# Attention and mixer on one core: the query projection and three engines' queues put in another order

## The chip, the cores and the metric

The kernel runs on one core of a Trainium2 chip. The core has TensorE (matmuls, PE in the views), VectorE (DVE), ScalarE (ACT), GpSimd (POOL) and the queue of SyncE (SP), which here only issues transfers. Each engine takes its instructions in the order of its own program, and they meet through semaphores. The metric is the device time of one execution in microseconds; lower is better.

## The reference

The program adds to x the causal attention of its layer norm, and then runs a second part (feed-forward, a gated state-space block, feed-forward). The change touches the attention only. For 8 batch rows of 512 tokens and 1024 features, with 32 query heads of 32 and one shared key and value head:

```python
q = (x @ wq_w.T + wq_b).reshape(b, t, H, HD)
k1 = k[:, :, 0, :]
v1 = v[:, :, 0, :]
scores = jnp.einsum('bqhd,bkd->bhqk', q, k1) / jnp.sqrt(jnp.float32(HD))
scores = jnp.where(causal, scores, -jnp.inf)
weights = jax.nn.softmax(scores, axis=-1)
attn = jnp.einsum('bhqk,bkd->bqhd', weights, v1)
return attn @ wo_w.T + wo_b
```

## The kernel before

The attention works in groups of four heads: 8 groups for each of 8 batch rows, 64 groups in all. A group's query projection, `q_part`, has eight chunks c = 0 to 7 of three matmuls each (high by high, high by low, low by high parts); the last one raises `q_ready`. ScalarE copies the product with its bias into `q_hi` (`q_high`), VectorE writes the rest into `q_lo` (`q_low`). SyncE's `stack` copies both into one of two buffers of `q_stack`; it waits until the group that used the buffer two groups earlier has had its last `turned_scores`.

A score matrix is computed twice. `scores(G, u)`, 11 units u, has query positions on the partitions; VectorE's `tops` takes each row's maximum (`top`). `tops_turned` transposes the maxima, ScalarE's `copy_rows` and SyncE's `shift` put them into `q_stack` as one more row, and `turned_scores(G, u)`, again 11 units, gives the scores less the maximum, keys on the partitions. ScalarE's `exps` makes `pt` of each, GpSimd's `cut` zeroes what the mask forbids in each of four blocks k, and `weigh_first` (k = 0) and `weigh_rest` (k = 1, 2, 3) multiply by the values and by ones. VectorE inverts (`invert`) and multiplies (`divide`), ScalarE and GpSimd write the result as `at_hi` and `at_lo` (`finish_high`, `finish_low`), and after eight groups `output` applies the last weight.

The groups are a software pipeline, written out by hand. In step M an engine works on turned scores of group M, scores of M+1, the projection of M+2, `weigh_rest` and the division of M-1, and SyncE loads `wq` of group M+3. The two score kinds alternate on TensorE, one unit of each per u, in two banks each: scores unit n waits for the maximum of unit n-2, turned unit n for the exponential of unit n-2. `load_wq(M+3)` waits for `q_ready` of M+2, as it overwrites that group's weights.

Four kinds of step matter. Steps M of remainder 0 to 5 by 8 have the projection inside the step; there are 48 that also have a group M in them. They are called ordinary here. A step of remainder 6 (for M+2 a new batch row, `next_row`) has the layer norm, the transposes, keys and values of the new row, and the whole projection at its end. A step of remainder 7 is the late one: there the projection starts only at u = 1. At the end of a step of remainder 0 the eight halves of `output` of the row before follow.

What the change touches lies in four places, each a loop over STEPS: GpSimd's (lines 278 to 298), ScalarE's (347 to 379), VectorE's (455 to 501) and TensorE's (628 to 666).

Of the kernel before, what the change touches and what calls it, by code (L numbers as in the profile page):

```python
# [14 lines left out]
def attention_program(nc, x, wq_t, wkv_t, wo_t, bq, bkv, kv_scale, bo, ident, ident_b, causal_b, wq_split, x1):  # L15
# [3 lines left out]
    TILES, CH = T // P, D // P  # L19
    GROUPS, GH = D // P, P // HEAD  # L20
# [14 lines left out]
    with ExitStack() as ctx:  # L35
# [130 lines left out]
        def next_row(M):  # L166
            return (M + 2) // GROUPS if (M + 2) % GROUPS == 0 and M + 2 < NG else None
# [6 lines left out]
        def inside(G):  # L174
            return 0 <= G < NG

        with nc.Block(no_gpsimd_drain=True) as block:
# [75 lines left out]
            @block.gpsimd  # L253
            def _(pool):
                def inv_sqrt(b, t):
                    n = TILES * b + t
                    pool.wait_ge(mv_done, n + 1)
                    nc.gpsimd.tensor_scalar(var_eps[:, t % 2:t % 2 + 1], mean_var[:, t % 2, 1:2], EPS, None, ALU.add).then_inc(eps_done, 1)
                    pool.wait_ge(eps_done, n + 1)
                    nc.gpsimd.tensor_tensor(inv_std[:, t % 2:t % 2 + 1], var_eps[:, t % 2:t % 2 + 1], neg_half[:, :],  # L260
                                            ALU.pow).then_inc(std_done, 1)

                def cut(G, k):
                    pool.wait_ge(exp_done, U * G + (4, 8, 10, 11)[k])
                    diagonal = pt[k][:, :, 0:P]
                    nc.gpsimd.affine_select(diagonal, diagonal, [[0, GH], [1, P]], ALU.is_ge, 0.0, base=0,  # L266
                                            channel_multiplier=-1).then_inc(sel_done, 1)

                def finish_low(G):
                    pool.wait_ge(ohi_done, G + 1)  # L270
                    c = G % GROUPS
                    nc.gpsimd.tensor_tensor(at_lo[:, c, :], att[:, :], at_hi[:, c, :].bitcast(F32), ALU.subtract).then_inc(olo_done, 1)  # L272

                def add_bias(b, t):
                    pool.wait_ge(xr_in[t % 2], r_load(b, t) * DMA)
                    nc.gpsimd.tensor_tensor(xr[:, t % 2, :], xr[:, t % 2, :], bo_rows[:, :], ALU.add).then_inc(r_bias, 1)

                for M in STEPS:
                    if M == -2:
                        inv_sqrt(0, 0)  # L280
                        inv_sqrt(0, 1)
                    if (b := next_row(M)) is not None:
                        inv_sqrt(b, 2)
                    if inside(M):
                        cut(M, 0)
                    if inside(M - 1):
                        finish_low(M - 1)
                    if b is not None:
                        inv_sqrt(b, 3)
                    if inside(M):  # L290
                        for k in range(1, TILES):
                            cut(M, k)
                    if M % GROUPS == 5 and inside(M + GROUPS):
                        inv_sqrt(M // GROUPS + 1, 0)
                        inv_sqrt(M // GROUPS + 1, 1)
                    if (b := last_row(M)) is not None:
                        for t in range(TILES):
                            add_bias(b, t)

            @block.scalar  # L300
            def _(act):
# [45 lines left out]
                for M in STEPS:  # L347
                    b = next_row(M)
                    if inside(M):
                        copy_rows(M)  # L350
                    if b is not None:
                        x_high(b, 0)
                    if inside(M):
                        exps(M, (0, 1))
                    if b is not None:
                        x_high(b, 1)
                    if inside(M):
                        exps(M, (2, 3))
                    if inside(M):
                        exps(M, (4, 5))  # L360
                    if b is not None:
                        x_high(b, 2)
                    early = b is None and M % GROUPS != GROUPS - 1
                    if early and inside(M + 2):
                        q_high(M + 2)
                    if inside(M):
                        exps(M, (6,))
                    if inside(M - 1):
                        finish_high(M - 1)
                    if inside(M):  # L370
                        exps(M, (7, 8))
                    if b is None and not early and inside(M + 2):
                        q_high(M + 2)
                    if inside(M):
                        exps(M, (9, 10))
                    if b is not None:
                        x_high(b, 3)
                        kv_out(b)
                        q_high(M + 2)

            @block.vector
            def _(dve):
# [72 lines left out]
                for M in STEPS:  # L455
                    b = next_row(M)
                    if M == -2:
                        for t in range(2):
                            moments(0, t)
                            normalise(0, t)  # L460
                    if b is not None:
                        x_low(b, 0)
                    for part in range(TILES):
                        if inside(M + 1):
                            tops(M + 1, ((0, 1), (2,), (3,), (4,))[part])
                        if inside(M - 1):
                            invert(M - 1, part)
                        if b is not None and part == 1:
                            x_low(b, 1)
                            moments(b, 2)  # L470
                    if inside(M + 1):
                        tops(M + 1, (5,))
                    if inside(M - 1):
                        divide(M - 1)
                    if b is not None:
                        normalise(b, 2)
                        moments(b, 3)
                    early = b is None and M % GROUPS != GROUPS - 1
                    if early and inside(M + 2):
                        q_low(M + 2)  # L480
                    if inside(M + 1):
                        tops(M + 1, (6, 7))
                    if b is not None:
                        x_low(b, 2)
                        normalise(b, 3)
                    if inside(M + 1):
                        tops(M + 1, (8, 9))
                    if b is None and not early and inside(M + 2):
                        q_low(M + 2)
                    if inside(M + 1):  # L490
                        tops(M + 1, (10,))
                    if b is not None:
                        x_low(b, 3)
                        kv_in(b)
                        q_low(M + 2)
                    if M % GROUPS == 5 and inside(M + GROUPS):
                        for t in range(2):
                            moments(M // GROUPS + 1, t)
                            normalise(M // GROUPS + 1, t)
                    if (b := last_row(M)) is not None:  # L500
                        add_residual(b)

            @block.tensor
            def _(pe):
# [123 lines left out]
                for M in STEPS:  # L628
                    b = next_row(M)
                    project = b is None and inside(M + 2)  # L630
                    late = M % GROUPS == GROUPS - 1
                    if project and not late:
                        q_part(M + 2, (0,))
                    if inside(M):
                        tops_turned(M)
                    if project and not late:
                        q_part(M + 2, (1, 2))
                    if b is not None:
                        transposes(b, 0)
# [5 lines left out]
                    for u in range(U):  # L645
                        if inside(M):
                            turned_scores(M, u)
                        if u + 2 < U and inside(M + 1):
                            scores(M + 1, u + 2)
                        if u == 1 and b is not None:  # L650
                            transposes(b, 1)
                        if project and not late and u < 5:
                            q_part(M + 2, (u + 3,))
                        if project and late and 1 <= u <= CH:
                            q_part(M + 2, (u - 1,))
                        if u == 5 and inside(M):
                            weigh_first(M)
                        if u == 5 and b is not None:
                            transposes(b, 2)
# [846 lines left out]
```

## Time and profile before

| | us |
|---|---|
| median of 3 runs | 3945.88 (3942.47 to 3951.83) |
| the profiled execution | 3945.88 |
| its span, first to last instruction | 3944.2 |
| PE busy | 3167.6 (80%) |
| DVE busy | 1835.1 (47%) |
| ACT busy | 886.0 (22%) |
| POOL busy | 816.1 (21%) |
| PE busy from 0 to 2150 us (set-up and attention) | 1716.05 |
| mean granted TensorE clock | 0.871 |

1.7 us of the profiled execution lie outside its span. The attention takes the first 2.2 ms. PE's 20% of idle time is a mean over stages; the rows below show where in a step it lies. Matmuls overlap, so the distance between the starts of two rows tells more than the duration of one.

### The profile page before, as it was taken

What the parts mean: (1) busy time and instruction counts of PE and PEld (TensorE: products, weight loads), DVE (VectorE), ACT (ScalarE), POOL (GpSimd) and SP (SyncE); (2) the same over time, 40 slices, a digit from 0 to 9 for tenths busy, and PEclk for the clock granted to TensorE, in tenths of its full rate; (3) what the DMA queues carried; (4) which work ended last, traced back from release to release, by engine and by line L of the source; (5) the groups of instructions that cost most, each with busy time, mean ns of one, the idle gap of its engine ahead of it and who ended that gap; (6) DMA issues with size and microseconds to landing.
All of it is one profiled execution on the core that took longest, in us unless ns stands there. A gap on an engine that the chain in (4) does not pass through costs nothing. (4 is left out here: it accounts for less than half of the span.)

```text
span 3944.2 us, 42257 instructions
## 1 busy us (share of the span) xinstructions
PE 3167.6 (80%) x16896; PEld 2380.2 (60%) x16896; DVE 1835.1 (47%) x3009; ACT 886.0 (22%) x1620; POOL 816.1 (21%) x1011
## 2 busy tenths in 40 slices
PE   0787978879888798798888778878787878787868
PEld 0565656657566576465665366757575757666656
DVE  4354352443533435435243236555564656564633
ACT  3132221321322213213122013121212122121221
POOL 0011111111111111121112033223232323232311
PEclk9888989979889899897887778988888889898878
DMA  6343233333433334333321400000001010101000
GB/s 214 75 92 72 81 71 90 91 69 81 95 78 79 78 81 97 67 89 78 89 68 44 149 22 22 17 27 11 33 6 38 6 38 6 38 3 41 1 22 22
DMA packets 98086, 234.62 MB, mean 59 GB/s; under 512 B 11962, under 2 KB 31546, under 8 KB 97890
## 3 DMA queue, kind: packets, MB, share of 16 engines
q1 hardware_dynamic: 93376, 228.72, 22.5%
q10 hardware_dynamic: 4514, 3.16, 0.3%
q8 instruction: 139, 2.28, 0.3%
q14 instruction: 57, 0.47, 0.0%
HBM read 139.04 MB, written 41.94 MB: 46 GB/s over the span
## 5 line engine op out<-in xcount | busy, mean ns | idle before, releaser
L414 DVE TENSOR_REDUCE top<-ps_attn 128x1 f32<-128x512 f32 (+3 forms) x704 | 425.4, 624 | 648.6 <-PE ps_attn L568 648.2
L324 ACT ACTIVATE pt<-ps_attn 128x512 f32<-128x512 f32 (+1 forms) x704 | 383.3, 559 | 969.0 <-PE ps_attn L590 967.9
L565 PE MATMUL ps_attn<-k_stack,q_stack 96*128 96x512 f32 (+3 forms) x1024 | 339.4, 389 | 233.1 <-DMA q_stack<-q_lo 173.8
L1250 PE MATMUL ps_mixer<-m_w_hi,m_xt_hi 128*128 128x512 f32 x1024 | 428.2, 418 | 77.3 <-DVE m_xt_lo L1089 77.3
L1251 PE MATMUL ps_mixer<-m_w_hi,m_xt_lo 128*128 128x512 f32 x1024 | 414.9, 405 | 0.0
L1252 PE MATMUL ps_mixer<-m_w_lo,m_xt_hi 128*128 128x512 f32 x1024 | 413.6, 404 | 0.0
L266 POOL TENSOR_SCALAR_AFFINE_SELECT pt<-pt 128x512 f32<-128x512 f32 x256 | 159.7, 634 | 1161.4 <-ACT pt L324 1160.5
L565 PEld LDWEIGHTS ps_attn<-k_stack,q_stack 96*128 96x128 f32 x1024 | 199.2, 215 | 310.3 <-DMA q_stack<-q_lo 185.3
L590 PE MATMUL ps_attn<-q_stack,k_stack 97*128 97x512 f32 (+3 forms) x1024 | 312.4, 368 | 6.1 <-DMA q_stack<-top_rows 5.0
L507 PE MATMUL ps_attn<-xn_hi,wq_hi 128*128 128x512 f32 x512 | 250.2, 489 | 60.3 <-DMA wq_lo<-wq_split 53.2
L1250 PEld LDWEIGHTS ps_mixer<-m_w_hi,m_xt_hi 128*128 128x128 f32 x1024 | 202.6, 198 | 130.4 <-DVE m_xt_lo L1089 87.7
L423 DVE RECIPROCAL att<-ps_attn 128x128 f32<-128x128 f32 x256 | 241.2, 944 | 16.9 <-PE ps_attn L598 16.9
L590 PEld LDWEIGHTS ps_attn<-q_stack,k_stack 97*128 97x128 f32 x1024 | 193.3, 213 | 86.2 <-issue 48.8
L1089 DVE TENSOR_TENSOR m_xt_lo<-ps_mixer,m_xt_hi 128x512 fp32r<-128x512 f32 x192 | 125.7, 686 | 233.4 <-ACT m_xt_hi L1001 233.2
L1252 PEld LDWEIGHTS ps_mixer<-m_w_lo,m_xt_hi 128*128 128x128 f32 x1024 | 201.8, 197 | 44.7
L1251 PEld LDWEIGHTS ps_mixer<-m_w_hi,m_xt_lo 128*128 128x128 f32 x1024 | 203.0, 198 | 42.4 <-issue 1.9
L508 PE MATMUL ps_attn<-xn_hi,wq_lo 128*128 128x512 f32 x512 | 223.4, 436 | 0.0
L509 PE MATMUL ps_attn<-xn_lo,wq_hi 128*128 128x512 f32 x512 | 222.2, 434 | 0.0
L598 PE MATMUL ps_attn<-pt,v_sb 128*32 128x512 f32 (+3 forms) x2048 | 203.0, 470 | 4.9 <-POOL pt L266 3.6
L507 PE MATMUL ps_attn<-wo_hi,at_hi 128*128 128x512 f32 x512 | 201.2, 393 | 6.2 <-POOL at_lo L272 6.2
L508 PE MATMUL ps_attn<-wo_hi,at_lo 128*128 128x512 f32 x512 | 200.6, 392 | 0.0
L509 PE MATMUL ps_attn<-wo_lo,at_hi 128*128 128x512 f32 x512 | 200.4, 391 | 0.0
(193 smaller groups left out, 5269.5 us busy)
## 6 DMA issues: line engine op xcount, KB each, us to landing
xr<-in_a_x SPq DMA_DIRECT2D x64, 512.0 KB, 4.6
wq_hi<-wq_split SPq DMA_DIRECT2D x64, 512.0 KB, 3.6
wq_lo<-wq_split SPq DMA_DIRECT2D x64, 512.0 KB, 4.6
q_stack<-q_hi SPq DMA_DIRECT2D x128, 256.0 KB, 5.6
q_stack<-q_lo SPq DMA_DIRECT2D x64, 256.0 KB, 6.8
x<-xr SPq DMA_DIRECT2D x32, 512.0 KB, 2.6
m_xs<-x SPq DMA_DIRECT2D x32, 512.0 KB
out<-m_xs SPq DMA_DIRECT2D x32, 512.0 KB
```

Of the source, the lines that this page charges most:

```text
L324: nc.scalar.activation(pt[k][:, heads[0]:heads[0] + len(heads), :].rearrange("p j t -> p (j t)"), ps[:, ST0 + n % 2, 0:width * len(heads)] ...
L414: nc.vector.tensor_reduce(out, ps[:, S0 + n % 2, 0:width * len(heads)].rearrange("p (j k) -> p j k", k=width), AX.X, ALU.max).then_inc(s_u ...
L423: nc.vector.reciprocal(att[:, cols], ps[:, DEN, cols]).then_inc(inv_done, 1)
L507: nc.tensor.matmul(out, a_hi, b_hi, start=first, stop=False)
L508: nc.tensor.matmul(out, a_lo, b_hi, start=False, stop=False)
L509: return nc.tensor.matmul(out, a_hi, b_lo, start=False, stop=last)
L565: nc.tensor.matmul(bank[:, m * width:(m + 1) * width], q_stack[0:KROWS, G % 2, j, i * P:(i + 1) * P], k_stack[0:KROWS, b % 2, 0:width], st ...
L590: mm = nc.tensor.matmul(ps[:, ST0 + n % 2, m * width:(m + 1) * width], k_stack[:, b % 2, k * P:(k + 1) * P], q_stack[:, G % 2, j, k * P:T] ...
L598: mm = nc.tensor.matmul(ps[j * HEAD:(j + 1) * HEAD, bank, k * P:T], side, pt[k][:, j, :], start=(k == 0), stop=(k == TILES - 1))
L1250: nc.tensor.matmul(out, a_hi, b_hi, start=first, stop=False)
L1251: nc.tensor.matmul(out, a_lo, b_hi, start=False, stop=False)
L1252: return nc.tensor.matmul(out, a_hi, b_lo, start=False, stop=last)
```

## The change

In GpSimd's loop the cuts of blocks 1 to 3 go from the end of their step to the start of the next, and the cut of block 0 goes ahead of `inv_sqrt(b, 2)`. On ScalarE `finish_high` goes ahead of unit 6 of the exponentials; `q_high` goes from before unit 6 (or after unit 8 in the late step) to after unit 7. On VectorE `q_low` goes from before the maxima of units 6 and 7 (or after unit 9 in the late step) to after them. On TensorE chunks 6 and 7 of the projection go from u = 3 and 4 to u = 4 and 6, and the late step gets the same places as the ordinary ones.

```diff
@@ GpSimd
+                    if inside(M - 1):
+                        for k in range(1, TILES):
+                            cut(M - 1, k)
+                    if inside(M):
+                        cut(M, 0)
                     if (b := next_row(M)) is not None:
                         inv_sqrt(b, 2)
-                    if inside(M):
-                        cut(M, 0)
                     if inside(M - 1):
                         finish_low(M - 1)
                     if b is not None:
                         inv_sqrt(b, 3)
-                    if inside(M):
-                        for k in range(1, TILES):
-                            cut(M, k)
@@ ScalarE
-                    early = b is None and M % GROUPS != GROUPS - 1
-                    if early and inside(M + 2):
-                        q_high(M + 2)
-                    if inside(M):
-                        exps(M, (6,))
                     if inside(M - 1):
                         finish_high(M - 1)
                     if inside(M):
-                        exps(M, (7, 8))
-                    if b is None and not early and inside(M + 2):
+                        exps(M, (6, 7))
+                    if b is None and inside(M + 2):
                         q_high(M + 2)
                     if inside(M):
-                        exps(M, (9, 10))
+                        exps(M, (8, 9, 10))
@@ VectorE
-                    early = b is None and M % GROUPS != GROUPS - 1
-                    if early and inside(M + 2):
-                        q_low(M + 2)
                     if inside(M + 1):
                         tops(M + 1, (6, 7))
...
-                    if inside(M + 1):
-                        tops(M + 1, (8, 9))
-                    if b is None and not early and inside(M + 2):
+                    if b is None and inside(M + 2):
                         q_low(M + 2)
                     if inside(M + 1):
-                        tops(M + 1, (10,))
+                        tops(M + 1, (8, 9, 10))
@@ TensorE
-                    late = M % GROUPS == GROUPS - 1
-                    if project and not late:
+                    if project:
                         q_part(M + 2, (0,))
                     if inside(M):
                         tops_turned(M)
-                    if project and not late:
+                    if project:
                         q_part(M + 2, (1, 2))
...
-                        if project and not late and u < 5:
-                            q_part(M + 2, (u + 3,))
-                        if project and late and 1 <= u <= CH:
-                            q_part(M + 2, (u - 1,))
+                        if project and u in (0, 1, 2, 4, 6):
+                            q_part(M + 2, ({0: 3, 1: 4, 2: 5, 4: 6, 6: 7}[u],))
```

VectorE in an ordinary step, from the division (att) to the last maximum. The maxima of units 6 and 7 are 128x1, those of 8 and 9 are 128x2, that of unit 10 is 128x4. Before:

```order
L427 TENSOR_TENSOR att<-ps_attn,att 128x512
L433 SCALAR_TENSOR_TENSOR q_lo<-ps_attn,bq_sb,q_hi 128x512
L414 TENSOR_REDUCE top<-ps_attn 128x1 x2
L414 TENSOR_REDUCE top<-ps_attn 128x2 x2
L414 TENSOR_REDUCE top<-ps_attn 128x4
```

and after:

```order
L422 TENSOR_TENSOR att<-ps_attn,att 128x512
L409 TENSOR_REDUCE top<-ps_attn 128x1 x2
L428 SCALAR_TENSOR_TENSOR q_lo<-ps_attn,bq_sb,q_hi 128x512
L409 TENSOR_REDUCE top<-ps_attn 128x2 x2
L409 TENSOR_REDUCE top<-ps_attn 128x4
```

The instruction that writes q_lo has moved from before the maxima of units 6 and 7 to before those of units 8 and 9.

ScalarE in late steps and ordinary ones alike, from the first exponentials to the next copy of the maxima, after the change (units 0 to 3 are 128x512, 4 to 7 are 128x384, 8 to 10 are 128x512 again):

```order
L324 ACTIVATE pt<-ps_attn 128x512 x4
L324 ACTIVATE pt<-ps_attn 128x384 x2
L338 CAST at_hi<-att 128x512
L324 ACTIVATE pt<-ps_attn 128x384 x2
L331 ACTIVATE q_hi<-ps_attn,bq_sb 128x512
L324 ACTIVATE pt<-ps_attn 128x512 x3
```

The copy into q_hi stands behind unit 7; in the ordinary steps before it stood between units 5 and 6, and at_hi between units 6 and 7.

GpSimd at the end of a step of remainder 5 and the start of the next. Here var_eps and inv_std are the inverse deviations of tiles 0 and 1, then 2, of the new row. Before:

```order
L266 AFFINE_SELECT pt<-pt 128x4x128 x2
L266 AFFINE_SELECT pt<-pt 128x512
L258 TENSOR_SCALAR var_eps<-mean_var 128x1
L260 TENSOR_TENSOR inv_std<-var_eps,neg_half 128x1
L258 TENSOR_SCALAR var_eps<-mean_var 128x1
L260 TENSOR_TENSOR inv_std<-var_eps,neg_half 128x1
```

and after:

```order
L258 TENSOR_SCALAR var_eps<-mean_var 128x1
L260 TENSOR_TENSOR inv_std<-var_eps,neg_half 128x1
L258 TENSOR_SCALAR var_eps<-mean_var 128x1
L260 TENSOR_TENSOR inv_std<-var_eps,neg_half 128x1
L266 AFFINE_SELECT pt<-pt 128x4x128 x2
L266 AFFINE_SELECT pt<-pt 128x512
```

The cuts of blocks 1 to 3 now stand behind the first two deviations of the new row.

## Rows read from the trace of the kernel before

**Rows 1.** Waits of all engines: us in total, times, longest us.

```profile
PE ps_attn L565 <- DMA q_stack<-q_lo: 173.8, 43, 11.1
```

**Rows 2.** Timeline, end of one ordinary step to the next: start us, us, engine, line.

```profile
706.85 0.79 PE L590 MATMUL ps_attn<-q_stack,k_stack 97*128 97x256 f32 x6
...
707.74 1.21 SPq L216 DMA_DIRECT2D q_stack<-q_hi  x2
...
715.90 0.50 PE L565 MATMUL ps_attn<-k_stack,q_stack 96*128 96x512 f32 x1 [3.29 <-DMA q_stack<-q_lo]
```

**Rows 3.** Timeline, second half of the step that follows.

```profile
723.55 0.68 DVE L427 TENSOR_TENSOR att<-ps_attn,att 128x512 f32<-128x512 f32 x1
...
723.79 0.45 PE L507 MATMUL ps_attn<-xn_hi,wq_hi 128*128 128x512 f32 x1
...
724.54 0.34 PE L590 MATMUL ps_attn<-q_stack,k_stack 97*128 97x384 f32 x1
...
725.05 1.07 PE L598 MATMUL ps_attn<-pt,v_sb 128*32 128x512 f32 x8
...
725.31 0.68 ACT L331 ACTIVATE q_hi<-ps_attn,bq_sb 128x512 fp32r<-128x512 f32 x1
...
726.02 0.75 DVE L433 SCALAR_TENSOR_TENSOR q_lo<-ps_attn,bq_sb,q_hi 128x512 fp32r<-128x512 f32 x1 [1.79 <-ACT q_hi L331]
...
726.90 0.45 PE L590 MATMUL ps_attn<-q_stack,k_stack 97*128 97x384 f32 x1
727.29 0.50 PE L565 MATMUL ps_attn<-k_stack,q_stack 96*128 96x256 f32 x2
...
727.75 0.34 PE L590 MATMUL ps_attn<-q_stack,k_stack 97*128 97x384 f32 x1
...
727.95 1.29 DVE L414 TENSOR_REDUCE top<-ps_attn 128x2 f32<-128x512 f32 x2 [0.25 <-PE ps_attn L568]
...
728.28 1.05 ACT L324 ACTIVATE pt<-ps_attn 128x384 f32<-128x384 f32 x2
...
728.70 0.66 PE L565 MATMUL ps_attn<-k_stack,q_stack 96*128 96x128 f32 x4
...
729.48 0.79 PE L590 MATMUL ps_attn<-q_stack,k_stack 97*128 97x256 f32 x6
```

**Rows 4.** Timeline, a step of remainder 0, around its first weighing.

```profile
638.56 0.67 DVE L427 TENSOR_TENSOR att<-ps_attn,att 128x512 f32<-128x512 f32 x1
...
639.69 1.07 PE L598 MATMUL ps_attn<-pt,v_sb 128*32 128x512 f32 x8
```

**Rows 5.** Timeline, a late step from the weights' issue on, and the next step's start.

```profile
589.66 0.43 SPq L207 DMA_DIRECT2D wq_lo<-wq_split  x1
...
601.39 0.80 PE L565 MATMUL ps_attn<-k_stack,q_stack 96*128 96x512 f32 x1 [8.31 <-DMA q_stack<-q_lo]
...
617.69 0.80 PE L590 MATMUL ps_attn<-q_stack,k_stack 97*128 97x256 f32 x6
...
618.25 0.43 SPq L207 DMA_DIRECT2D wq_lo<-wq_split  x1
...
624.90 0.79 PE L507 MATMUL ps_attn<-xn_hi,wq_hi 128*128 128x512 f32 x1 [6.42 <-DMA wq_lo<-wq_split]
...
631.40 0.51 PE L565 MATMUL ps_attn<-k_stack,q_stack 96*128 96x512 f32 x1
```

**Rows 6.** Timeline, end of a step of remainder 5, and the step of remainder 6.

```profile
800.95 1.22 POOL L266 TENSOR_SCALAR_AFFINE_SELECT pt<-pt 128x512 f32<-128x512 f32 x2 [0.28 <-ACT pt L324]
...
805.88 0.57 POOL L260 TENSOR_TENSOR inv_std<-var_eps,neg_half 128x1 f32<-128x1 f32 x1
...
806.01 1.51 PE L598 MATMUL ps_attn<-pt,v_sb 128*32 128x384 f32 x8
...
829.92 1.04 DVE L395 TENSOR_SCALAR xr<-xr,mean_var,inv_std 128x1024 f32<-128x1024 f32 x1 [2.46 <-POOL inv_std L260]
```

**Rows 7.** Windows: start:end, length, busy us of PE, PEld, DVE, ACT, POOL; granted clock, DMA share, GB/s.

```profile
632.94:645.00 12.06, 12.06 (x71) 9.12 (x72) 9.93 (x16) 6.33 (x12) 2.50 (x3) 1.00 0.26 87
...
716.00:719.50 3.50, 3.50 (x11) 2.65 (x12) 3.00 (x5) 0.60 (x1) 0.00 (x0) 0.59 0.00 0
```

## The prediction

> **What bounds the kernel now.** I read the page first, then the waits, then the timeline of whole steps, then windows for the clock. The attention is bound by a loop that runs through TensorE and one transfer, not by TensorE alone. The waits put 173.8 us of idle PE time, 43 times, on the stack of the queries [rows 1]. The timeline shows why: `stack(M+2)` may start only when the last turned scores of step M are done, at 707.64 (706.85 + 0.79); it is issued at 707.74, and the first scores of the next step start at 715.90, after 3.29 us of idle PE [rows 2]. From the last turned scores to the next first scores is thus 8.26 us whatever is queued there, as long as it is shorter. Chunks 0 to 2, the turned maxima and the weighing of the group before fill some 5 us of it. So a step costs 8.26 us plus the time from the first scores to the last turned scores, 715.90 to 730.27, 14.4 us. What the change does to that second part is what counts, and it counts once in each ordinary step, also where `output` follows, since PE then waits inside the part.
>
> **Ordinary steps, the main term.** One chunk costs 0.75 us of PE (723.79 to 724.54) [rows 3]. Chunk 6 stays ahead of the first weighing; chunk 7 leaves from there. The weighing then starts at 725.05 - 0.75 = 724.30, just behind the division it also needs (723.55 + 0.68 = 724.23), takes 1.85 us as before (725.05 to 726.90), so that turned unit 6 starts at 726.15. Its maxima of units 6 and 7 are no longer behind `q_low`, which is a gain: before, VectorE stood 1.79 us in front of `q_low` [rows 3], and scores 8 waited with it.
>
> Now the other side. Turned 6 takes 0.2, scores 8 0.46 (727.29 to 727.75), chunk 7 0.75: turned unit 7 starts at 727.56. Its exponential starts 0.53 later (727.75 to 728.28) and takes 0.53 (half of 1.05): 728.62. `q_high` stands directly behind it and takes 0.68: 729.30. `q_low` follows, 0.70 until the next can start: 730.00. Only then comes the maximum of unit 8, half of 1.29: 730.65. Scores 10 share a bank with unit 8 and wait for it. Behind scores 10 stand turned 9 and 10: 0.78 (728.70 to 729.48) and 0.79, so the last turned scores end at 732.22 against 730.27 before: +1.95 us. Between turned 7 and scores 10 PE has only turned 7, scores 9 and turned 8, some 1.1 us, and idles 2 us. The pair `q_high`, `q_low` was hidden before by the first weighing (1.85 us) that stood behind chunk 7; its cover is gone, and what is late next is the maximum of unit 8. In a step without the slow clock at its start the division is the cap: it ends at 639.23, 0.46 us before the weighing at 639.69 [rows 4], so only 0.46 of the 0.75 us is saved and the loss is 2.2 us. I take 2.0 us, times 48 steps: **+96 us**. The bounds: if nothing were saved before the weighing, 1.95 + 0.75 = 2.7 us; if half of the chain from chunk 7 to the maximum of unit 8 (3.1 us) overlapped work in a way I don't see, about 0.4 us.
>
> **The weights' load.** It is issued at `q_ready`, now near 727.7 (last issue 0.4 later). With the stack beside it, which slows both, 6.65 us from the last issue are shown (618.25 to 624.90) [rows 5]: by that chunk 0 of the next step would start at 734.7 at the latest, 2.5 us behind the last turned scores. That lies within the 3.29 us that PE would idle anyway [rows 2]: nothing. If the stack is in turn held up behind the end of the weights, it is at most 1 us in each of the 32 steps in which it sets the next start. I take nothing for it; the upper end is 30 us.
>
> **Late steps.** There are 7 with a group in them. Before, PE idles 8.31 us for the stack, then does all eight chunks inside the step (601.39 to 618.49, 17.1 us), and because `q_ready` comes at its end, the next step's chunk 0 waits 6.42 us for the weights; first scores to first scores is 601.39 to 631.40, 30.0 us [rows 5]. Now chunks 0 to 2 stand ahead, where PE idled. They wait for weights just issued, so the pattern of rows 5 (weights issued 618.25, first scores 631.40, 13.15 us) moves to this step: issued at 589.66, scores at 602.81, 1.4 us later than now. The part behind it is that of an ordinary step, 14.4 + 2.0, less the slow clock at its start, worth 1.4 us (below): 15.0 us; and the gap to the next step is 8.26 us as elsewhere. That gives 1.4 + 15.0 + 8.3 = 24.7 us against 30.0, but the step after it, now at full clock from its start [rows 7], will begin at the slow one like the others, which costs it 1.4: net -3.9 us; I take **-3.5 x 7 = -25 us**, bounds -5.5 and -1. The same change in the step before group 0, where nothing else runs: -2 us.
>
> **GpSimd.** In steps of remainder 5 (7 of them followed by a new row) the cuts of blocks 1 to 3 ended at 802.17; now they follow the second deviation, which ends at 806.45, and need 1.9 us, while `weigh_rest` started at 806.01 and waits for all of them [rows 6]. It starts near 808.4: +2.4 us, not covered, as PE ran on without a wait there: **+17 us**. In steps of remainder 0 the cuts go behind the four bias additions, but `output`, eight halves of 24 matmuls, stands between them and `weigh_rest`: nothing. `inv_sqrt(b, 2)` behind the cut of block 0: the cut is ready before the moments are, nothing. `finish_high` ahead of one exponential: `finish_low` and so `inv_sqrt(b, 3)`, for which VectorE waits 2.46 us [rows 6], come 0.5 us sooner, 7 times: **-3.5 us**.
>
> **Sum.** 96 - 25 - 2 + 17 - 3.5 = +82.5 us on the profiled execution, 3945.88 us, which is also the median of the runs: 4028.4, rounded to **4028 us**.
>
> **Rivals.** *The moved chunk pays (faster).* Chunk 7 leaves the stretch in which PE is the bound for one in which it waited on maxima. For it: VectorE's 1.79 us in front of `q_low` vanish, and PE reaches the weighing 0.46 to 0.75 us sooner [rows 3, 4]. It decides if chunk 7 to the maximum of unit 8 took less than the 1.1 us of PE work beside it; the rows say 3.1. It would give -0.6 x 48 = -29, with the other terms (-13.5) -42: 3903 us. Chance 0.10.
>
> *The chain overlaps in part.* If ScalarE and VectorE get to the pair early enough that only about 0.4 us of the 2 us is left: +19 - 13.5, 3951 us, within the measurement or little above. Chance 0.08.
>
> *The clock falls for longer.* Behind the 3.29 us wait the granted clock is 0.59 (1.2 GHz for most of that stretch) from 716.0 to 719.5 [rows 7]; 3.5 us at 0.59 hold the work of 2.1 us at full clock, so a stretch costs 1.4 us. A step of remainder 0, with no such wait ahead, goes its whole length at 1.00, 2.4 GHz [rows 7]. The new wait of 2 us inside the step and one for the weights thin PE's work. If each ordinary step gets one more such slow stretch where it counts, it is 1.4 x 48 = +67 us on top: 4095 us. Against it: the slow stretch would often fall into the gap that the stack covers. Chance 0.12. The Trainium skill, "TensorE: Matmul & The Clock Gate", section "HAM oscillation — how this bites in real kernels", describes this case: tiles whose matmuls each follow a transfer wait begin at half rate every time. The trace agrees for the waits of 3.29 us; no row shows it for 2 us of idle time within work.
>
> **How the numbers follow.** My forecast has 0.70. Its own range is 3985 to 4065: 1.2 to 2.7 us for the main term. The 8-in-10 range is 3975 to 4090, reaching into the clock rival and the lower end of the main term. A measurement of this kernel can't tell 0.2%, 8 us, from nothing: faster 0.10, same 0.05, slower 0.85.
>
> **What the profile after would show.** Right: in an ordinary step `q_lo` is followed, not preceded, by the wait for scores 10; PE waits on the maxima about 2 us in each, 48 times, some 90 us in all; VectorE's wait in front of `q_lo` grows to 3 us or more; the late step's 8.31 us for the stack is gone and a wait for the weights of 6 us stands before chunk 0 there, while the one in the next step is under 2.5 us; `weigh_rest` waits on GpSimd in 7 steps; the second part of the program is unchanged. Wrong: the first scores to the last turned scores at 14.4 us or less, or a slow clock in a second place of each step.

## The result, and the profile after

The changed kernel takes 4063.12 us (median of 4 runs, 4055.42 to 4073.06) against 3944.18 (3940.03 to 3951.83) of the kernel before: a ratio of 1.0301 with a 95% interval of 1.0273 to 1.0328, +119 us where +82.5 was forecast. The profiled execution took 4055.45 us. The sign is the one forecast. The time lies in the forecast's own range, 2 us under its upper end, and several terms of the sum were not of the size forecast.

Page of the changed kernel, its span and first section:

```profile
span 4053.7 us, 42257 instructions
## 1 busy us (share of the span) xinstructions
PE 3232.0 (80%) x16896; PEld 2404.1 (59%) x16896; DVE 1824.1 (45%) x3009; ACT 884.8 (22%) x1620; POOL 820.8 (20%) x1011
```

The instructions are the same in number; the difference is in waits and in the clock. Waits of the changed kernel (who, for whom: us in total, times, longest):

```profile
DVE q_lo L428 <- ACT q_hi L331: 216.7, 56, 4.0
...
PE ps_attn L555 <- DVE top L409: 169.1, 157, 3.2
...
PE ps_attn L497 <- DMA wq_lo<-wq_split: 78.9, 40, 7.0
...
PE ps_attn L555 <- DMA q_stack<-q_lo: 42.5, 40, 2.7
...
PE ps_attn L588 <- POOL pt L266: 22.2, 10, 2.7
```

The two of them that have grown for PE, in the kernel before:

```profile
PE ps_attn L565 <- DVE top L414: 57.7, 41, 3.9
...
PE ps_attn L507 <- DMA wq_lo<-wq_split: 53.2, 11, 7.5
```

PE's wait for the stack, 173.8 us before [rows 1], is 42.5 now. That looks like a gain, and is not one: PE now waits 169.1 us for VectorE's maxima, where it was 57.7, and 78.9 us for the weights, where it was 53.2. One ordinary step of the changed kernel (timeline: start us, us, engine, line), second half, through the gap to the next step's first scores:

```profile
776.23 0.45 PE L580 MATMUL ps_attn<-q_stack,k_stack 97*128 97x384 f32 x1
...
777.56 0.34 PE L580 MATMUL ps_attn<-q_stack,k_stack 97*128 97x384 f32 x1
...
777.75 0.33 SPq L207 DMA_DIRECT2D wq_hi<-wq_split  x1
...
778.12 0.43 SPq L207 DMA_DIRECT2D wq_lo<-wq_split  x1
...
778.32 0.68 ACT L331 ACTIVATE q_hi<-ps_attn,bq_sb 128x512 fp32r<-128x512 f32 x1
...
779.04 0.75 DVE L428 SCALAR_TENSOR_TENSOR q_lo<-ps_attn,bq_sb,q_hi 128x512 fp32r<-128x512 f32 x1 [4.00 <-ACT q_hi L331]
779.71 1.28 DVE L409 TENSOR_REDUCE top<-ps_attn 128x2 f32<-128x512 f32 x2
780.45 0.67 PE L555 MATMUL ps_attn<-k_stack,q_stack 96*128 96x128 f32 x4 [1.95 <-DVE top L409]
...
781.23 0.99 PE L580 MATMUL ps_attn<-q_stack,k_stack 97*128 97x256 f32 x6
...
782.29 1.21 SPq L216 DMA_DIRECT2D q_stack<-q_hi  x2
...
782.96 0.79 PE L497 MATMUL ps_attn<-xn_hi,wq_hi 128*128 128x512 f32 x1 [0.75 <-DMA wq_lo<-wq_split]
...
790.60 0.50 PE L555 MATMUL ps_attn<-k_stack,q_stack 96*128 96x512 f32 x1
```

This answers to [rows 2, 3]. Turned unit 7 starts at 777.56, behind chunk 7; the copy into q_hi comes behind its exponential, q_lo behind that after 4.00 us of idle VectorE (1.79 before), then the maximum of unit 8, and scores 10 after 1.95 us of idle PE. From turned unit 6 to scores 10 it takes 4.22 us; before it took 728.70 - 726.90 = 1.80.

Steps differ, so I took, for every step of both traces, the distances between the starts of such rows, and of each the median over the steps of one remainder by 8. F is the first scores, W the first weighing, E the end of the last turned scores; F to E is called the step part below, and E to the next F the gap:

| remainder | F to E before, after | turned 0 to W | turned 6 to scores 10 | E to next F | whole step before, after | difference |
|---|---|---|---|---|---|---|
| 0 | 13.59, 18.59 | 6.77, 7.64 | 1.80, 4.22 | 49.62, 50.59 | 63.10, 69.20 | +6.10 |
| 1 | 13.12, 15.62 | 7.23, 7.23 | 1.71, 4.21 | 8.16, 8.16 | 21.33, 23.78 | +2.45 |
| 2 | 14.66, 15.63 | 8.53, 7.23 | 1.80, 4.22 | 8.19, 8.22 | 22.77, 23.93 | +1.16 |
| 3 | 15.13, 15.63 | 8.74, 7.24 | 1.80, 4.21 | 8.14, 8.17 | 23.31, 23.80 | +0.49 |
| 4 | 15.67, 15.64 | 9.09, 7.23 | 1.80, 4.22 | 8.00, 9.35 | 23.72, 24.99 | +1.27 |
| 5 | 15.72, 17.16 | 9.14, 7.86 | 1.80, 4.21 | 9.08, 12.23 | 24.71, 29.35 | +4.64 |
| 6 | 24.33, 22.83 | | 5.75, 5.42 | 26.49, 30.67 | 50.55, 53.42 | +2.87 |
| 7 | 17.10, 16.28 | 8.91, 7.23 | 2.79, 4.21 | 13.01, 8.26 | 30.48, 24.76 | -5.72 |

The differences add up to 13.3 us for eight steps, about 106 us for 64. That is nearly all of the growth of the attention (first turned scores to last: 1990.1 us before, 2099.2 after). Ahead of group 0, 5.4 us were gained. The second part of the program, whose code is the same, took 1805.2 us in the one profile and 1811.0 in the other; in the profiles of the runs below it takes 1795 to 1809, so a difference of this size says nothing.

Every ordinary step loses 2.4 us between turned unit 6 and scores 10. Steps of remainder 2 to 5 get 1.3 to 1.9 us of it back ahead of the weighing: before, the slow clock behind the stack's wait lay there [rows 7]; now it mostly lies in the gap. Remainders 3 to 5 get 0.6 us more back between the first scores and the first turned scores (1.33 to 1.34 before, 0.74 to 0.75 after). In seven of the eight steps of remainder 1 the granted clock was 1.00 in the step part before, and there the whole 2.5 us is lost. Windows of the changed kernel (start:end, length, busy us of PE, PEld, DVE, ACT, POOL, granted clock, DMA share, GB/s):

```profile
782.20:787.30 5.10, 4.35 (x11) 2.92 (x10) 0.00 (x0) 0.90 (x3) 1.23 (x2) 0.50 0.83 126
...
871.00:877.00 6.00, 5.61 (x13) 4.50 (x14) 0.33 (x1) 0.00 (x0) 0.00 (x0) 0.50 0.00 0
```

and of the kernel before:

```profile
837.00:843.00 6.00, 5.43 (x24) 4.52 (x25) 0.52 (x1) 0.00 (x0) 0.00 (x0) 1.00 0.00 0
```

The first is the gap behind an ordinary step. PE, which has just idled 1.95 us, does the next step's chunks there at 0.50, 1.2 GHz. In remainders 1 to 3 that costs nothing, since the stack holds the next scores anyway: the gap is 8.16 to 8.22 us, as before. The weights and the slow clock use up the time in which PE used to idle. In remainder 4 the gap grew by 1.35 us; there SyncE issues two loads of x between the weights and the stack, and no run tests whether they are the cause. The other two windows are the same work, the keys' and values' projection in a step of remainder 6, once at 0.50 and once at 1.00: 13 matmuls against 24 in 6 us. There nothing covers it: from its first to its last matmul the projection took 5.3 to 5.4 us in all seven steps before, and 7.3 to 8.1 after. In the median that is 2.0 of the 4.2 us by which the gap behind that step grew. The rest stands behind the projection (last matmul of it to the next first scores 17.96 us before, 20.23 after), where the late step's chunk 0 now waits for its weights; with the late step alone changed it is 20.07.

GpSimd in the step behind one of remainder 5, timeline of the changed kernel:

```profile
836.99 0.57 POOL L260 TENSOR_TENSOR inv_std<-var_eps,neg_half 128x1 f32<-128x1 f32 x1
...
837.51 2.26 POOL L266 TENSOR_SCALAR_AFFINE_SELECT pt<-pt 128x512 f32<-128x512 f32 x3
...
839.83 1.51 PE L588 MATMUL ps_attn<-pt,v_sb 128*32 128x384 f32 x8 [2.65 <-POOL pt L266]
```

The three cuts stand behind the second deviation and the weighing waits 2.65 us for them, where PE ran on before [rows 6].

### The profile page after: what moved, and what is told of

The parts are those of the page before. It is cut to its first block and busy times, and to the rows that moved or that the text cites. A ratio compares the mean times of both kernels' runs of the same rounds, so it can differ in the third digit from the quotient of the medians.

```text
span 4053.7 us, 42257 instructions
## 1 busy us (share of the span) xinstructions
PE 3232.0 (80%) x16896; PEld 2404.1 (59%) x16896; DVE 1824.1 (45%) x3009; ACT 884.8 (22%) x1620; POOL 820.8 (20%) x1011
## 5 line engine op out<-in xcount | busy, mean ns | idle before, releaser
L555 PE MATMUL ps_attn<-k_stack,q_stack 96*128 96x512 f32 (+3 forms) x1024 | 320.2, 372 | 214.1 <-DVE top L409 169.1
L555 PEld LDWEIGHTS ps_attn<-k_stack,q_stack 96*128 96x128 f32 x1024 | 188.2, 202 | 304.4 <-DVE top L409 229.6
L497 PE MATMUL ps_attn<-xn_hi,wq_hi 128*128 128x512 f32 x512 | 266.9, 521 | 86.2 <-DMA wq_lo<-wq_split 78.9
L498 PE MATMUL ps_attn<-xn_hi,wq_lo 128*128 128x512 f32 x512 | 236.1, 461 | 0.0
L499 PE MATMUL ps_attn<-xn_lo,wq_hi 128*128 128x512 f32 x512 | 234.5, 458 | 0.0
```

The lines of the kernel that those rows point to most:

```text
L497: nc.tensor.matmul(out, a_hi, b_hi, start=first, stop=False)
L498: nc.tensor.matmul(out, a_lo, b_hi, start=False, stop=False)
L499: return nc.tensor.matmul(out, a_hi, b_lo, start=False, stop=last)
L555: nc.tensor.matmul(bank[:, m * width:(m + 1) * width], q_stack[0:KROWS, G % 2, j, i * P:(i + 1) * P], k_stack[0:KROWS, b % 2, 0:width], st ...
```

## Experiments

The table gives for each run the ratio to runs of the kernel before on the same chip. The kernel before varies between chips (medians 3957.45 and 3946.14), so the ratios are compared.

| run | median us | before beside it | ratio, 95% interval |
|---|---|---|---|
| the change | 4063.12 | 3944.18 | 1.0301 (1.0273 to 1.0328) |
| chunks 6 and 7 back | 4066.01 | 3957.45 | 1.0283 (1.0255 to 1.0311) |
| the pair later | 4025.44 | 3957.45 | 1.0166 (1.0137 to 1.0195) |
| both | 3924.76 | 3946.14 | 0.9947 (0.9923 to 0.9972) |
| GpSimd's order alone | 3979.59 | 3957.45 | 1.0065 (1.0039 to 1.0091) |
| late step alone | 3919.63 | 3957.45 | 0.9910 (0.9882 to 0.9938) |
| late step, chunks behind the weighing | 3907.21 | 3946.14 | 0.9914 (0.9891 to 0.9937) |
| and the residual loads later | 3894.01 | 3946.14 | 0.9896 (0.9851 to 0.9941) |
| and five chunks ahead | 3822.34 | 3946.14 | 0.9723 (0.9672 to 0.9774) |

**Chunks back, pair left.** On the changed kernel:

```diff
-                        if project and u in (0, 1, 2, 4, 6):
-                            q_part(M + 2, ({0: 3, 1: 4, 2: 5, 4: 6, 6: 7}[u],))
+                        if project and u < 5:
+                            q_part(M + 2, (u + 3,))
```

> The changed kernel with chunks 6 and 7 of the projection back at u = 3 and 4, in the late step too; the queues of ScalarE, VectorE and GpSimd stay as changed. Theory A: the loss of an ordinary step comes from where q_high and q_low stand (behind the exponential of unit 7, in front of the maximum of unit 8). Then chunk 7 only moves from behind the first weighing to before it: the weighing starts up to 0.75 us later and scores 10 wait about 3.5 us behind turned unit 6 instead of 4.2, which cancels; 4045 to 4060 us. Theory B: the loss comes from chunk 7 standing behind the weighing, uncovered. Then the loss of about 2 us in 48 steps goes: about 3965 us.

Timeline of that run, an ordinary step:

```profile
727.28 0.44 PE L580 MATMUL ps_attn<-q_stack,k_stack 97*128 97x384 f32 x1
...
729.41 0.75 DVE L428 SCALAR_TENSOR_TENSOR q_lo<-ps_attn,bq_sb,q_hi 128x512 fp32r<-128x512 f32 x1 [3.20 <-ACT q_hi L331]
730.07 1.28 DVE L409 TENSOR_REDUCE top<-ps_attn 128x2 f32<-128x512 f32 x2
730.81 1.12 PE L555 MATMUL ps_attn<-k_stack,q_stack 96*128 96x128 f32 x4 [1.95 <-DVE top L409]
```

With no chunk behind the weighing PE still idles the same 1.95 us, and from turned unit 6 to scores 10 it takes 3.53 us, as theory A had it. The ratio is that of the change within the intervals. Theory B falls: putting chunk 7 back ahead of the weighing saves no time while the pair stands where it does.

What cancels the 0.7 us is not what theory A named. In steps at full clock the weighing starts no later (7.23 us behind turned unit 0) and the step part is 14.9 us, 0.7 shorter than in the changed kernel. But in six of the eight steps of remainder 2 the granted clock between first scores and weighing is 0.68 to 0.82, where it was 1.00 in all eight in the changed kernel, and the step part is 16.8 to 17.8 us.

**Pair later, chunks left.** On the changed kernel:

```diff
-                        exps(M, (6, 7))
+                        exps(M, (6, 7, 8))
                     if b is None and inside(M + 2):
                         q_high(M + 2)
                     if inside(M):
-                        exps(M, (8, 9, 10))
+                        exps(M, (9, 10))
@@ VectorE
+                    if inside(M + 1):
+                        tops(M + 1, (8, 9))
                     if b is None and inside(M + 2):
                         q_low(M + 2)
                     if inside(M + 1):
-                        tops(M + 1, (8, 9, 10))
+                        tops(M + 1, (10,))
```

> The changed kernel with q_high one exponential later (behind unit 8) and q_low two maxima later (between units 9 and 10). Theory A: scores 10 no longer wait for q_low; from turned unit 6 to scores 10 it takes about 2.4 us instead of 4.2, in 48 ordinary and 7 late steps: -1.8 x 55 = -100 us, 3950 to 3970 us. Theory B: chunk 7 behind the weighing stays uncovered, and the maximum of unit 10 with the turned maxima behind it gets late instead: less than 30 us of gain, above 4030 us.

The first half came as theory A said: turned unit 6 to scores 10 fell to 2.10 us, and F to E to 13.45 to 13.47 us in all ordinary steps but those of remainder 5 (14.23). The time fell by half of what was expected, 1.0301 to 1.0166, some 53 us. Its timeline and its waits show where the rest went:

```profile
721.30 0.43 SPq L207 DMA_DIRECT2D wq_lo<-wq_split  x1
...
722.19 0.83 PE L582 MATMUL ps_attn<-q_stack,k_stack 97*128 97x256 f32 x6
...
723.11 1.21 SPq L216 DMA_DIRECT2D q_stack<-q_hi  x2
...
727.64 0.80 PE L499 MATMUL ps_attn<-xn_hi,wq_hi 128*128 128x512 f32 x1 [4.62 <-DMA wq_lo<-wq_split]
...
734.72 0.50 PE L557 MATMUL ps_attn<-k_stack,q_stack 96*128 96x512 f32 x1
```

```profile
PE ps_attn L499 <- DMA wq_lo<-wq_split: 226.8, 49, 8.3
```

The weights are issued when chunk 7 is done and now land 4.62 us after PE wants them for the next step's chunk 0, and the turned maxima and the weighing stand behind chunk 0. The gap, 8.2 us in the changed kernel, is 10.9 to 12.6 in remainders 1 to 4. So the change had put two limits at nearly the same place: the pair in front of scores 10, and the late weights behind the step.

**Both.** The two edits above together:

> Chunks 6 and 7 back at u = 3 and 4 and the pair q_high, q_low later, both at once, GpSimd's order as changed. With the pair alone moved, the step part fell from 15.63 to 13.45 us, but the gap behind it grew from 8.2 to 11 to 12.6 us, with 226.8 us of PE waits on the weights. Theory: that is the weights' load, issued at the end of chunk 7, which now comes to 2 us before the stack's transfers. With chunk 7 two units earlier the load is issued some 3 us earlier: the gap is back at 8.2 to 8.5 us, the step part 13.5 to 15.5 (slow clock behind the stack wait), and what remains against the kernel before is GpSimd's +22 us less the late step's gain of some 28 us: 3935 to 3960 us beside 3957. Rival: the gap grows for another reason (the stack is issued behind a later q_low): it stays at 11 us and the time above 4010 us.

The gap is back at 8.16 to 8.44 us in remainders 1 to 4, F to E 13.0 to 14.5, the waits on the weights 69.1 us, 16 times, and the ratio 0.9947. Going from 1.0301 to there is some 140 us. One edit alone gave nothing, the other 53 us, both together 140: the two parts do not add up. The rival (a stack held by the later q_low) falls. Two kernels here differ in the pair's place alone: with the chunks back the ratio is 1.0283 with the pair where the change puts it and 0.9947 one exponential and two maxima later, some 133 us apart.

What is left of the change in the second of them is mainly GpSimd's order and the late step; the ratios of these two alone, next, multiply to 0.9974, which agrees with 0.9947 within the intervals. So the loss is explained by the pair's place and the late weights.

**GpSimd's order alone**, on the kernel before (the first hunk of the change):

> The kernel before with only the order of GpSimd's queue changed. By the prediction weigh_rest waits 2.4 us for the cuts in the 7 steps after a step of remainder 5: +17 us, 3961 us. By the trace after, in which the gap behind those steps grew by 3.15 us: +22 us, 3966 us. Rival: the wait is covered, or clock and other steps hide it: within 8 us of 3944.

The gap behind steps of remainder 5 grew from 9.08 to 12.32 us, the steps of remainder 0, where the cuts go behind the bias additions, did not change (62.94 against 63.10), and the ratio is 1.0065, 15 to 36 us. The forecast of 17 us had the place and lies at the low end of that.

**The late step alone**, on the kernel before:

```diff
-                    early = b is None and M % GROUPS != GROUPS - 1
+                    early = b is None
...
-                    late = M % GROUPS == GROUPS - 1
+                    late = False
```

> The kernel before with the late step made like the ordinary ones of the kernel before (chunks 0 to 2 ahead, 3 to 7 at u = 0 to 4, q_high before unit 6, q_low before units 6 and 7). By the prediction -3.5 us for each of 7 late steps and -2 us before group 0: 3917 us. By the trace after, where the late step itself gained 5.7 us but the step behind it lost some 3 us (its shift row and a slower clock) and the step ahead of it over 1 us: -1.5 to -2 us each, about 3930 us.

The late step itself fell from 30.48 to 21.37 us, more than in the changed kernel, as its part is not stretched by the pair. The step behind it grew from 63.10 to 65.92 and the one ahead of it from 50.55 to 52.93. The ratio is 0.9910: 25 to 47 us gained, which holds the prediction's 27 at its low end and not my later 14.

**Chunks 0 to 2 of the late step behind the weighing.** On the kernel before, with `early = b is None` on ScalarE and VectorE as in the run above:

```diff
                     if inside(M - 1):
                         weigh_rest(M - 1)
+                    if project and late:
+                        q_part(M + 2, (0, 1, 2))
...
-                        if project and not late and u < 5:
+                        if project and u < 5:
                             q_part(M + 2, (u + 3,))
-                        if project and late and 1 <= u <= CH:
-                            q_part(M + 2, (u - 1,))
```

> The kernel before with the late step's chunks 0 to 2 behind weigh_rest instead of ahead of it, chunks 3 to 7 at u = 0 to 4, the pair in its ordinary place. With chunk 0 ahead (the run with the late step alone changed) the gap ahead of the late step grew by 2.4 us, as chunk 0 waits for weights issued a moment ago and the weighing stands behind it. Theory: here turned maxima and weighing fill that wait, the gap is 26.2 us as before: 7 x 2.2 = 15 us below the run with the late step alone changed (3920 beside 3957), 3903 us. Rival: the stack's landing sets that gap and the growth was the clock of the projection of keys: no gain, 3920 us.

The gap ahead of the late step is 25.85 us, where it was 28.57 in the run above, as the theory says, but the two steps after it took 0.7 and 0.8 us more, and the ratios, 0.9910 and 0.9914, can't be told apart. In the place it is right, in the time it is unclear.

**The residual loads behind the shift row.** On top of the run above. In the changed kernel, as in the kernel before, the two loads stand ahead of it (timeline of the changed kernel):

```profile
641.83 1.09 SPq L197 DMA_DIRECT2D xr<-in_a_x  x2
...
642.96 0.58 SPq L221 DMA_DIRECT2D q_stack<-top_rows  x1
...
650.81 0.79 PE L580 MATMUL ps_attn<-q_stack,k_stack 97*128 97x512 f32 x1 [1.53 <-DMA q_stack<-top_rows]
```

```diff
                     if inside(M):
                         shift(M)
+                    if (b := last_row(M)) is not None:
+                        load_r(b, 0)
+                        load_r(b, 1)
...
-                    if M % GROUPS == GROUPS - 1 and inside(M):
-                        load_r(M // GROUPS, 0)
-                        load_r(M // GROUPS, 1)
```

> As the run before it, and the first two residual loads of a row are issued behind the next step's shift row instead of ahead of it. In the changed kernel first scores to first turned scores took 2.57 us in steps of remainder 0, with 1.53 us of PE wait for the shift row, against 1.5 before and 0.75 elsewhere. Theory: the two loads of 512 KB ahead of the shift row hold it up: the time falls to 0.75 to 1.3 us, 7 x 1.5 = 10 us. Rival: the shift row is late because the turned maxima are: no change beyond 4 us.

First scores to first turned scores in steps of remainder 0 fell from 2.69 to 1.20 us and the step from 66.71 to 64.55, so the loads did hold the row up. In the time it does not show: 0.9896 against 0.9914 is inside the intervals.

**Five chunks ahead.** On top of the last two:

```diff
-                        q_part(M + 2, (1, 2))
+                        q_part(M + 2, (1, 2, 3, 4))
...
-                        q_part(M + 2, (0, 1, 2))
+                        q_part(M + 2, (0, 1, 2, 3, 4))
...
-                        if project and u < 5:
-                            q_part(M + 2, (u + 3,))
+                        if project and u < 3:
+                            q_part(M + 2, (u + 5,))
```

> As the run before it, with five chunks of the projection ahead of the first scores instead of three, and the last three at u = 0 to 2, in every step. The 3.3 us that PE idles for the stack hold two chunks (1.5 us). In steps of remainder 2 to 5 of the kernel before, turned unit 0 to the first weighing took 8.5 to 9.1 us with the slow clock behind that wait and 7.23 at full clock (remainder 1). Theory: idle time falls to under 2 us, the clock stays up, and the step part goes from 14.7 to 15.7 to 13.1 us: 4 x 8 x 2 = 65 us, about 3830 us. Rival: VectorE's maxima and divisions set the part, the clock falls anyway: under 20 us of gain.

It is the fastest of all: 0.9723 (0.9672 to 0.9774). By the interval that is 89 to 129 us better than the kernel before; the two medians, 3822.34 and 3946.14, lie 124 us apart. By the ratios it is 5.6% better than the changed kernel. Its timeline, the gap of an ordinary step:

```profile
685.51 0.79 PE L590 MATMUL ps_attn<-q_stack,k_stack 97*128 97x256 f32 x6
...
686.38 1.22 SPq L216 DMA_DIRECT2D q_stack<-q_hi  x2
...
694.54 0.50 PE L565 MATMUL ps_attn<-k_stack,q_stack 96*128 96x512 f32 x1 [1.92 <-DMA q_stack<-q_lo]
```

The gap is still 8.2 us and PE still idles 1.92 of it, where it idled 3.29 [rows 2], but two chunks have left the step part. F to E in remainders 2 to 5 is 14.26, 13.30, 13.45 and 13.00 us, against 14.66 to 15.72 in the kernel before. Part of that is the clock: turned unit 0 to the weighing is 7.23 to 7.60 us in three of them, and 8.50 in remainder 2.

## Why the prediction came out as it did

- **The main term's mechanism** was right: the pair q_high, q_low in front of the maximum of unit 8, 1.95 us of idle PE in front of scores 10 (2 forecast), VectorE's wait in front of q_low 4.00 us (3 or more forecast). The two runs with the chunks back, 1.0283 and 0.9947, show that the pair's place does it. The prediction spoke of the cover that the weighing gave behind chunk 7. With chunk 7 back ahead of the weighing that cover is still missing and PE idles the same 1.95 us: what counts is that q_high stands behind the exponential of unit 7. Chunk 7 itself has its 0.7 us, which show at full clock only.
- **Its size was taken from one step.** The step of [rows 2, 3] has 14.4 us from F to E; the medians before are 13.12 to 15.72. The forecast +2.0 us in each came out as +5.0, +2.5, +1.0, +0.5, 0.0 and +1.4, in all 10.4 us for six steps, 83 us where 96 was forecast. After the change remainders 1 to 4 are at 15.63 in the median, because the slow clock has left their step part. Where it stays, the part still grows: the step shown above, of remainder 3 and at a granted clock of 0.88 in the mean, has 16.6 us.
- **The time saved ahead of the weighing** was put at 0.46 us for a step without the slow clock. In remainder 1, nearly all at full clock in both kernels, turned unit 0 to the weighing is 7.23 us before and after: nothing was saved, and the loss is 2.5 us where 2.2 was reckoned.
- **"The weights' load: nothing"** held for the changed kernel and hid its importance. The waits for the weights in ordinary steps are about 0.7 us each, inside the gap. But removing the pair's cost alone gave back only half, since the weights took over. I had costed each limit by itself and not asked what would be bound if the other were gone.
- **Where the clock falls** was the step that failed. I had let the slow stretch stay at the start of each step. It moved into the gap, which helps remainders 2 to 5, and in remainder 6 onto the keys' and values' projection (2.0 us in the median, not covered), in remainder 0 ahead of the first weighing (0.69 to 0.85 between first scores and weighing, 1.00 in seven of eight steps before). The rival of a longer slow clock had the direction in part, but not one more stretch in each step that counts: the time is 32 us below its 4095. What the prediction held against that rival, that the slow stretch would often fall into the gap, is what remainders 1 to 4 show.
- **The late step.** 24.76 us from first scores to first scores were measured. The prediction's 24.7 is not the same distance, as it holds the 1.4 us by which the step was to start later: forecast were 15.0 + 8.3 = 23.3 us. The gap is right (8.26), the step part is 16.28. More was missed beside it. The next step's shift row waits behind two residual loads, +1.1 us, and the gap with `output` grew by 1 us, which I put to the slow clock at its start. Remainder 0 lost 6.1 us where 3.6 was forecast, remainder 6 lost 2.9 where 0.9 was (the 1.4 us at the late step's start less 0.5).
- **finish_high.** The 0.5 us forecast were nearly there: VectorE's wait of 2.46 us [rows 6] is at most 2.1 now. The step part of remainder 6 shrank by 1.5 us, but the gap behind it lost more, by the clock above.
- **Ahead of group 0** 5.4 us were gained, 2 were forecast.
- **GpSimd.** 2.4 us forecast, 2.65 in the row, 3.15 in the gap with the slow clock behind the wait; the bias additions ahead of the cuts cost nothing, as said.
- **The sum.** For a group of eight steps the forecast was +10 us and the traces show +13.3; the difference is remainders 0 and 6 with +4.5 and the late step with +1.0, less remainders 1 to 5, where the forecast was 2.4 us too high. Most of it is the clock and the shift row, as far as the rows show. That errors of both signs offset each other is luck, and it keeps the time inside the range. Between the profiled execution (4055.45) and the median (4063.12) lie another 8 us that the trace can't explain.

What stays open: why the projection of keys and values is at half clock in one kernel and at full in the other. The traces narrow it down. It was at 1.00 in all seven steps of the kernel before and of the four runs with GpSimd's order alone, the late step alone, its chunks behind the weighing, and the residual loads later. It was partly slow (0.65 to 0.73) in all seven of the changed kernel and in six of seven of each run built on it; with five chunks ahead, in one of seven. So neither GpSimd's order nor the late step does it by itself, and the places of chunks 6 and 7 and of the pair make no difference. `finish_high` ahead of unit 6, which these kernels share, is left, or several changes at once; no run changed it alone.

## What to carry to other kernels

In a pipeline over in-order queues, an instruction that waits for a long chain costs what stands behind it; put it behind the last thing that another engine needs soon, and look at what that other engine then waits for. When two limits lie close together, taking one away shows little: undo both before you give up a cause, and read the gap and the part separately by kind of step. The waits for a transfer that can't start earlier are the place for work which is now elsewhere: moving two chunks there gave 1.7% by the ratios, more than any other single edit to the kernel before.

## What the runs showed of the hardware

- PE's granted clock was 0.50 in the 5.1 us behind a step whose longest idle time was 1.95 us, with 0.75 us more just after; I had expected that only of the waits of over 3 us.
- With the weights (two transfers of 512 KB) issued 1.8 us ahead of the stack (three of 256 KB) the weights came 6.3 us after their last issue (721.30 to 727.64), and in the changed kernel, issued 4.2 us ahead, 4.8 us after (778.12 to 782.96). In these two rows the same load is 1.5 us slower with the stack closer behind it.
